# Keys and queries of the first self pair as fp32 products of the raw weights, in a transformer block on eight cores, with the order of all steps laid anew

### What does this kernel compute?

```python
h = _layernorm(x, ln1_g, ln1_b)
x = _attention(h, h, sa_wq, sa_wk, sa_wv, sa_wo, sa_bo) + x
h = _layernorm(x, ln2_g, ln2_b)
x = _attention(h, cond_emb, ca_wq, ca_wk, ca_wv, ca_wo, ca_bo) + x
h = _layernorm(x, ln3_g, ln3_b)
p = h @ ff_w1 + ff_b1
a, gate = (p[..., :D_FF], p[..., D_FF:])
h = a * jax.nn.gelu(gate, approximate=False) @ ff_w2 + ff_b2
return h + x
```

### Which lines change?

The first self pair (0) and one cross pair (10) are put among the whole pairs. Q(0), K(0, 0), K(0, 1) and Q(10) are then fp32 matmuls of the raw weights and h_full; the high and the low part of the weights of pairs 0 and 10 are no longer made. All steps stand in a new order; the number of warm-up matmuls is the same. The ends of rows with "..." are cut here.

```diff
-WHOLE_PAIRS = (8, 9, 12, 13)
+WHOLE_PAIRS = (0, 8, 9, 10, 12, 13)
...
-    do(("ring", FIRST_RING), ("warm", 13, PV_BANK), ("fill", 0), ("stats", 0), ("root", 0), ("centre", 0), ("turn", 0, 0), ("turn", 0, 1))
-    do(("warm", 6, PV_BANK), ("h_low", 0), ("split", "qk", 0), ("K_again", 0, 0), ("h_low", 1), ("split", "wv", 0), ("K_again", 0, 1), ("root", 1))
-    do(("stats", 1), ("Q", 0), ("K", 0, 0), ("centre", 1), ("load", "qk", 4), ("turn", 1, 0), ("turn", 1, 1), ("V", 0, 0), ("h_low", 2), ("h_low", 3))
-    do(("split", "qk", 1), ("V", 0, 1), ("K_low", 0, 0), ("fill", 1), ("Q_low", 0), ("K", 0, 1), ("V", 0, 2), ("V", 0, 3), ("K_low", 0, 1))
-    do(("bias", 0), ("X", 0, 0), ("X", 0, 1), ("X", 0, 4), ("X", 0, 5), ("X", 0, 2), ("X", 0, 3), ("X", 0, 6), ("X", 0, 7), ("columns", 0))
...
+    do(("ring", FIRST_RING), ("warm", 13, PV_BANK), ("fill", 0), ("stats", 0), ("root", 0), ("K_again", 0, 0), ("centre", 0), ("turn", 0, 0))
+    do(("turn", 0, 1), ("h_low", 0), ("h_low", 1), ("split", "wv", 0), ("stats", 1), ("root", 1), ("warm", 6, PV_BANK), ("centre", 1), ("Q", 0))
+    do(("K", 0, 0), ("turn", 1, 0), ("K_again", 0, 1), ("turn", 1, 1), ("V", 0, 0), ("h_low", 2), ("V", 0, 1), ("h_low", 3), ("K", 0, 1))
+    do(("K_low", 0, 0), ("V", 0, 2), ("V", 0, 3), ("Q_low", 0), ("split", "qk", 1), ("fill", 1), ("K_low", 0, 1), ("bias", 0), ("X", 0, 0))
+    do(("X", 0, 1), ("X", 0, 4), ("X", 0, 5), ("table", "Exp"), ("X", 0, 2), ("X", 0, 3), ("X", 0, 6), ("X", 0, 7), ("columns", 0), ("move", 0))
...
@@ VectorE
-                if what == "qk" and 0 < G < PAIRS:
+                if what == "qk" and G < PAIRS:
...
@@ ScalarE
-                if what == "qk" and n == 0:
-                    act.wait_ge(s_qk[0], 16)
-                    act.activation(qk_hi[:, 0, :], qk_raw[:, 0, :], ACT.Copy).then_inc(s_qk0_hi, 1)
-                elif what == "qk" and n >= PAIRS:
+                if what == "qk" and n >= PAIRS:
...
@@ GpSimd
                 if what == "qk":
-                    if G == 0:
-                        pool.wait_ge(s_qk0_hi, 1)
-                    else:
-                        pool.wait_ge(s_qk_hi, pair_splits(G) - 1)
+                    pool.wait_ge(s_qk_hi, pair_splits(G))
```

More of the change, by code:

```diff
@@ L134, in schedule @@
-    do(("cross_X", 0, 0), ("cross_X", 0, 1), ("Q", 10), ("load", "qk", 13), ("Q", 11), ("Q_low", 9), ("move", 8), ("table", "Exp"), ("cross_X", 1, 0))
-    do(("bias", 1), ("Q_low", 10), ("load", "qk", 14), ("cross_X", 1, 1), ("move", 9), ("Q_low", 11), ("cross_X", 2, 0), ("load", "qk", 15))
-    do(("cross_X", 2, 1), ("move", 10), ("cross_V", 1, 1))
+    do(("ring", FIRST_RING), ("warm", 13, PV_BANK), ("fill", 0), ("stats", 0), ("root", 0), ("K_again", 0, 0), ("centre", 0), ("turn", 0, 0))
+    do(("turn", 0, 1), ("h_low", 0), ("h_low", 1), ("split", "wv", 0), ("stats", 1), ("root", 1), ("warm", 6, PV_BANK), ("centre", 1), ("Q", 0))
@@ new lines, in schedule @@
+    do(("K", 0, 0), ("turn", 1, 0), ("K_again", 0, 1), ("turn", 1, 1), ("V", 0, 0), ("h_low", 2), ("V", 0, 1), ("h_low", 3), ("K", 0, 1))
+    do(("K_low", 0, 0), ("V", 0, 2), ("V", 0, 3), ("Q_low", 0), ("split", "qk", 1), ("fill", 1), ("K_low", 0, 1), ("bias", 0), ("X", 0, 0))
+    do(("X", 0, 1), ("X", 0, 4), ("X", 0, 5), ("table", "Exp"), ("X", 0, 2), ("X", 0, 3), ("X", 0, 6), ("X", 0, 7), ("columns", 0), ("move", 0))
+    do(("K_low", 1, 0), ("Q_low", 1), ("K_again", 1, 0), ("K", 1, 0), ("K_again", 1, 1), ("split", "wv", 1), ("Q", 1), ("load", "qk", 4))
@@ new lines, in schedule @@
+    do(("V", 0, 4), ("split", "qk", 2), ("K", 1, 1), ("K_low", 1, 1), ("load", "qk", 5))
+    do(("ring", RING), ("V", 0, 5), ("V", 0, 6), ("V", 0, 7))
+    do(("S", 0, 0), ("S", 0, 1), ("X", 1, 0), ("X", 1, 1), ("X", 1, 2), ("X", 1, 3), ("S", 0, 2), ("S", 0, 3), ("V", 1, 0), ("S", 0, 4), ("X", 1, 4))
+    do(("X", 1, 5), ("X", 1, 6), ("X", 1, 7), ("S", 0, 5), ("S", 0, 6), ("S", 0, 7), ("K", 2, 0), ("columns", 1), ("P", 0, 0), ("P", 0, 1))
+    do(("P", 0, 2), ("P", 0, 3), ("P", 0, 4), ("P", 0, 5), ("P", 0, 6), ("P", 0, 7), ("move", 1), ("K_low", 2, 0), ("D", 0), ("split", "o", 0))
@@ new lines, in schedule @@
+    do(("S", 1, 0), ("K_again", 2, 0), ("load", "qk", 6), ("split", "ctx"), ("Q", 2), ("recip", 0), ("S", 1, 1), ("S", 1, 2), ("K", 2, 1))
+    do(("Q_low", 2), ("K_again", 2, 1), ("split", "qk", 3), ("V", 1, 1), ("S", 1, 3), ("K_again", 3, 0), ("S", 1, 4), ("K_low", 2, 1), ("V", 1, 2))
+    do(("normalise", 0), ("X", 2, 0), ("X", 2, 1), ("X", 2, 2), ("X", 2, 3), ("S", 1, 5), ("S", 1, 6), ("K_low", 3, 0), ("K", 3, 0), ("S", 1, 7))
+    do(("X", 2, 4), ("X", 2, 5), ("X", 2, 6), ("X", 2, 7), ("P", 1, 0), ("P", 1, 1), ("P", 1, 2), ("P", 1, 3), ("P", 1, 4), ("P", 1, 5), ("P", 1, 6))
@@ new lines, in schedule @@
+    do(("P", 1, 7), ("D", 1), ("recip", 1), ("split", "o", 1), ("columns", 2), ("o_low", 0), ("Q_low", 3), ("move", 2), ("Q", 3), ("V", 1, 3))
+    do(("o_high", 0), ("K_again", 3, 1), ("K", 3, 1), ("V", 1, 4), ("K_low", 3, 1), ("Y", 0), ("normalise", 1), ("split", "qk", 4), ("load", "o", 5))
+    do(("S", 2, 0), ("o_high", 1), ("load", "qk", 7), ("S", 2, 1), ("S", 2, 2), ("V", 1, 5), ("S", 2, 3), ("split", "qk", 5), ("X", 3, 0))
+    do(("X", 3, 1), ("X", 3, 2), ("X", 3, 3), ("S", 2, 4), ("load", "o", 6), ("o_low", 1), ("S", 2, 5), ("V", 1, 6), ("X", 3, 4), ("X", 3, 5))
@@ new lines, in schedule @@
+    do(("X", 3, 6), ("X", 3, 7), ("S", 2, 6), ("Q_low", 4), ("Q", 4), ("S", 2, 7), ("K_low", 4, 0), ("K", 4, 0), ("columns", 3), ("K", 4, 1))
+    do(("Y", 1), ("move", 3), ("split", "qk", 6), ("K_again", 4, 0), ("load", "qk", 8), ("P", 2, 0), ("P", 2, 1), ("P", 2, 2), ("P", 2, 3))
+    do(("P", 2, 4), ("P", 2, 5), ("P", 2, 6), ("P", 2, 7), ("D", 2), ("K_low", 4, 1), ("X", 4, 0), ("X", 4, 1), ("X", 4, 2), ("X", 4, 3))
+    do(("S", 3, 0), ("S", 3, 1), ("S", 3, 2), ("V", 1, 7), ("recip", 2), ("S", 3, 3), ("normalise", 2), ("S", 3, 4), ("S", 3, 5), ("load", "o", 7))
@@ new lines, in schedule @@
+    do(("K_again", 4, 1), ("K_again", 5, 0), ("S", 3, 6), ("X", 4, 4), ("X", 4, 5), ("X", 4, 6), ("X", 4, 7), ("Y", 2), ("S", 3, 7), ("K", 5, 0))
+    do(("Q", 5), ("columns", 4), ("K", 5, 1), ("load", "qk", 9), ("Q_low", 5), ("K_low", 5, 0), ("P", 3, 0), ("P", 3, 1), ("P", 3, 2), ("P", 3, 3))
+    do(("P", 3, 4), ("P", 3, 5), ("P", 3, 6), ("P", 3, 7), ("D", 3))
+    do(("S", 4, 0), ("split", "qk", 7), ("K_low", 5, 1), ("S", 4, 1), ("move", 4), ("X", 5, 0), ("X", 5, 1), ("X", 5, 2), ("X", 5, 3), ("load", "ca_wv"))
@@ new lines, in schedule @@
+    do(("K_again", 5, 1), ("load", "ca_wk"), ("recip", 3), ("S", 4, 2), ("S", 4, 3), ("S", 4, 4), ("S", 4, 5), ("normalise", 3), ("S", 4, 6))
+    do(("X", 5, 4), ("X", 5, 5), ("X", 5, 6), ("X", 5, 7), ("K", 6, 0), ("columns", 5), ("load", "o", 8), ("K_low", 6, 0), ("S", 4, 7), ("move", 5))
+    do(("K_low", 6, 1), ("K_again", 6, 0), ("K_again", 6, 1), ("Y", 3), ("Q", 6), ("K", 6, 1), ("P", 4, 0), ("P", 4, 1), ("P", 4, 2), ("P", 4, 3))
+    do(("P", 4, 4), ("P", 4, 5), ("P", 4, 6), ("P", 4, 7), ("D", 4), ("Q_low", 6), ("split", "ca_wv", 0), ("X", 6, 0), ("X", 6, 1), ("X", 6, 2))
@@ new lines, in schedule @@
+    do(("X", 6, 3), ("recip", 4))
+    do(("S", 5, 0), ("S", 5, 1), ("S", 5, 2), ("S", 5, 3), ("S", 5, 4), ("S", 5, 5), ("normalise", 4), ("X", 6, 4), ("X", 6, 5), ("X", 6, 6))
+    do(("X", 6, 7), ("S", 5, 6), ("K", 7, 0), ("load", "qk", 10), ("S", 5, 7), ("K_low", 7, 0), ("load", "o", 9), ("Q", 7), ("add", 5, 6))
+    do(("columns", 6), ("add", 5, 7), ("Y", 4), ("K", 7, 1), ("Q_low", 7), ("move", 6), ("K_low", 7, 1), ("P", 5, 0), ("P", 5, 1), ("P", 5, 2))
+    do(("P", 5, 3), ("P", 5, 4), ("P", 5, 5), ("P", 5, 6), ("split", "ca_wv", 1), ("X", 7, 0), ("X", 7, 1), ("X", 7, 2), ("X", 7, 3), ("K_again", 7, 0))
@@ new lines, in schedule @@
+    do(("S", 6, 0), ("K_again", 7, 1), ("S", 6, 1), ("P", 5, 7), ("D", 5), ("S", 6, 2), ("load", "qk", 11), ("recip", 5), ("load", "w2"))
+    do(("normalise", 5), ("S", 6, 3), ("S", 6, 4), ("X", 7, 4), ("X", 7, 5), ("X", 7, 6), ("X", 7, 7), ("S", 6, 5), ("load", "o", 10), ("S", 6, 6))
+    do(("S", 6, 7), ("columns", 7), ("add", 6, 5), ("Y", 5), ("add", 6, 6), ("P", 6, 0), ("add", 6, 7), ("P", 6, 1), ("P", 6, 2), ("P", 6, 3))
+    do(("P", 6, 4), ("P", 6, 5), ("recip", 6), ("P", 6, 6), ("P", 6, 7), ("D", 6))
@@ new lines, in schedule @@
+    do(("S", 7, 0), ("S", 7, 1), ("S", 7, 2), ("normalise", 6), ("S", 7, 3), ("move", 7), ("S", 7, 4), ("S", 7, 5), ("S", 7, 6), ("load", "o", 11))
+    do(("S", 7, 7), ("split", "ff", 0), ("split", "ff", 1), ("table", "Sqrt"), ("split", "qk", 11), ("recip", 7), ("normalise", 7), ("cross_K", 0))
+    do(("P", 7, 0), ("P", 7, 1), ("P", 7, 2), ("P", 7, 3), ("D", 7), ("P", 7, 4), ("P", 7, 5), ("P", 7, 6), ("P", 7, 7), ("Y", 6), ("load", "w1"))
+    do(("fill_cross",), ("cross_K_low", 0), ("cross_K", 1), ("Y", 7), ("residual", 0), ("cross_K_low", 1), ("cross_K", 2), ("root", 2), ("cross_K_low", 2))
@@ new lines, in schedule @@
```

(52 more changed lines are left out.)

6 lines of the change are left out of this document (2 added, 4 removed).

### What does the profiler show before the change?

One profiled execution on the slowest core, in us unless ns is written; L12 is line 12 of the kernel. 1 busy time (PEld: TensorE's weight loads), 2 busy tenths in 40 slices (PEclk: granted clock), 3 DMA queues, 4 the chain that ended last, 5 costly groups with the idle time before them and its releaser, 6 DMA issues.

```text
span 231.1 us, 4341 instructions; the slowest of 8 cores (229.7 to 231.1 us)
## 1 busy us (share of the span) xinstructions
PE 221.2 (96%) x1484; PEld 174.5 (76%) x1484; DVE 164.7 (71%) x300; ACT 135.7 (59%) x278; POOL 125.0 (54%) x102
## 2 busy tenths in 40 slices
...
DMA packets 14404, 17.34 MB, mean 75 GB/s; under 512 B 6032, under 2 KB 9840, under 8 KB 13936
## 3 DMA queue, kind: packets, MB, share of 16 engines
...
...
## 4 chain that ended last, share of the span: by engine, by line
PE 87%; DVE 5%; DMA 3%; issue 2%; ACT 1%; POOL 1%; SPq 0%; DVEq 0%; ACTq 0%; POOLq 0%
PE psum L534 63%; PE psum L658 11%; PE psum L625 4%; PE psum L777 3%; DMA probs<-in_x 2%; PE psum L746 2%; PE psum L812 2%; PE psum L552 1%; DVE h_full L905 1%; DVE keys L940 1%; DMA queries_late<-max_cols 1%; PE psum L561 1%; DVE queries L949 1%; DVE prob_sums L976 1%; DVE max_parts L956 1%
## 5 line engine op out<-in xcount | busy, mean ns | idle before, releaser
L1146 ACT ACTIVATE probs<-psum 128x512 f32<-128x512 f32 (+1 forms) x80 | 42.6, 602 | 29.9 <-PE psum L534 29.7
L1282 POOL TENSOR_TENSOR prob_sums<-prob_sums,probs 128x512 f32<-128x512 f32 x39 | 50.1, 1286 | 7.2 <-ACT probs L1146 2.4
L956 DVE TENSOR_REDUCE max_parts<-psum 128x1 f32<-128x512 f32 x64 | 39.8, 683 | 11.7 <-PE psum L625 11.6
L534 PEld LDWEIGHTS psum<-queries,keys 128*128 128x128 f32 x256 | 32.4, 190 | 5.5 <-issue 4.5
L981 DVE RECIPROCAL recip<-psum 128x256 f32<-128x256 f32 x16 | 28.1, 1755 | 11.6 <-PE psum L534 11.5
L534 PE MATMUL psum<-queries,keys 128*128 128x256 f32 x256 | 35.6, 288 | 0.0
L1282 POOL TENSOR_TENSOR prob_sums<-probs 128x512 f32<-128x512 f32 (+1 forms) x12 | 15.4, 1285 | 30.6 <-ACT probs L1146 30.6
L534 PE MATMUL psum<-h_both,pair_wqk_hi 128*128 128x512 f32 (+1 forms) x96 | 28.5, 384 | 2.5 <-POOL pair_wqk_lo L1253 2.5
L658 PE MATMUL psum<-probs,values 128*64 128x256 f32 x256 | 29.8, 383 | 0.0
L940 DVE TENSOR_TENSOR keys<-psum,keys 64x512 fp32r<-64x512 f32 x32 | 22.0, 689 | 9.6 <-ACT keys L1101 9.2
L1101 ACT ACTIVATE keys<-psum 64x512 fp32r<-64x512 f32 x32 | 19.0, 593 | 12.1 <-PE psum L534 11.8
...
## 6 DMA issues: line engine op xcount, KB each, us to landing
...
```

The costliest lines, as they stand in the source:

```text
L534: mm = pe.matmul(out_ap, w, x, start=first and i == 0, stop=last and i == len(pairs) - 1, skip_group_check=True)
L956: dve.tensor_reduce(m_part[:, J % 2, h, t, half:half + 1], psum[:, bank_of(item), :], AX.X, ALU.max).then_inc(s_x_read, 1)
L1146: act.activation(prob(U)[0:n, :], psum[0:n, bank, :], ACT.Exp, scale=SCALE).then_inc(s_exp, 1)
L1282: pool.tensor_tensor(total, first, prob(U)[0:n], ALU.add).then_inc(s_acc, 1)
```

### What were the times without the change?

| | before |
|---|---|
| median of 3 runs | 232.47 us (232.36 to 235.32) |
| profiled execution: its time | 232.9 us |
| profiled execution: span of the slowest core | 231.1 us |
| TensorE busy, weight loads | 221.2 us, 174.5 us |
| VectorE, ScalarE, GpSimd busy | 164.7, 135.7, 125.0 us |
| granted TensorE clock of the core | 0.993 |
| chain that ended last, share of TensorE | 87% |

### Faster or slower?

Change in run time: +1.4%.

The changed kernel is slower. The ratio of its time to the kernel before is 1.0137, with a 95% interval from 1.0078 to 1.0196: about 3.2 us more than 232.47 us.

A forecast was written before the change was run, and what follows sets the result against it. TensorE was taken to bound the kernel. A 1.2 us earlier V(0, 0) against 0.57 us of longer products gave 0.6 us less, 231.9 us; small waits perhaps closed made it 231.8 us, range 229.9 to 233.6 us.

The forecast's parts named there:

- Q(0) starts about 2.4 us earlier: Start of the kernel: the 2.46 us wait for the low part of the weights goes, so Q(0) starts about 2.4 us earlier.
- Little of it reaches the end, because the second turns wait for the centring: First self pair: TensorE waits for VectorE's centring after K(0, 0); V(0, 0) comes 1.2 us earlier, guessed 0.5 us included.
- The 0.5 us allowed as a guess for a less disturbed centring: Centring on VectorE near the start: 0.5 us more gain, a guess, because GpSimd disturbs it less.
- Whole products are longer, 0.38 us for a K and 0.19 us for Q(10): K(0, 1) and Q(10) together cost 0.57 us; longer Q(0) and K(0, 0) vanish in the wait.
- The new order elsewhere moves hidden gaps both ways; none of it is priced, but it may close one or two small waits: Rest of the kernel: the order's effect left unpriced; small waits perhaps closed, moving the likeliest time from 231.9 to 231.8 us.
- The low clock that followed the wait falls on the V products: Strongest way to end slower: wait moves behind K(0, 0), low clock costs V products 1.5 us, 233.5 us; no separate chance.
- the priced terms: Whole kernel: 1.2 us gained at the start against 0.57 us for longer K(0, 1) and Q(10), 0.6 us less in sum.

### Why was the prediction wrong?

The prediction was 231.8 us, in a range from 229.9 to 233.6 us; the kernel took 236.29 us, and by the ratio 1.4% more than before. The main cause is the new order of the cross pairs: with that stretch of the old order put back and all else of the change kept, the ratio to the kernel before fell from 1.0137 to 0.9992, and with that stretch alone put into the kernel before it rose to 1.0120.

- "Q(0) starts about 2.4 us earlier": nearly. Counted from the first transposition it came 1.9 us earlier (3.64 against 5.52 us, median of the cores).
- "Little of it reaches the end, because the second turns wait for the centring": right. TensorE waited 0.5 to 2.5 us there, depending on the core, and the first V product came 0.9 us earlier, not 1.2 us. The 0.5 us allowed as a guess for a less disturbed centring were there on four cores: their four centring steps took 1.5 us in place of 2.4 us, since GpSimd's subtraction of the V weights started 0.8 us earlier. Where those weights landed late, the steps took up to 3.2 us.
- "Whole products are longer, 0.38 us for a K and 0.19 us for Q(10)": right in kind and about right in size. The first score products for the maxima came 0.7 us earlier in the changed kernel, and 0.9 us with the whole pairs in the old order, against 0.8 us by the prediction (1.2 less 0.38); with these pairs whole and the old order the cross part grew by 0.13 us, less than the cores differ among themselves (47.2 to 48.7 us). K(0, 1) itself took 0.33 us more, as worked out at the end.
- "The new order elsewhere moves hidden gaps both ways; none of it is priced, but it may close one or two small waits": this is the step that failed. The order was most of the change. In the self part it gained 0.8 us, though not by closing waits: TensorE's idle time there stayed at 0.4 us. In the cross part it cost 3.2 us, five times what the priced terms gave; 2.4 us of that are TensorE waiting.
- "The low clock that followed the wait falls on the V products": this was given as the way to end slower, at 1.5 us and thus 233.5 us (by its own sum 233.3 to 233.4 us). It does happen, on few cores, and its size was right: at the first score products a core with late V weights and a lowered clock was 1.4 to 1.5 us behind one with weights as late and full clock. It was not what made this kernel slower, since the cross part costs its 3.2 us on cores with full clock too. With the cross order put back, a core with a lowered clock is 2.3 us longer than the others, late weights included, against 0.7 us in the kernel before. Since the slowest core counts, it takes away the 0.8 us that the median core gains with the cross order put back, and the 0.3 us it gains with the old order throughout. Even without the new cross order the prediction's 231.8 us would have been met only by the executions with no such core.

How the order costs 3.2 us is shown by three small edits of the changed kernel that bring the stretch from 50.9 to 48.15 us. In the new order VectorE's low part of the output of pair 9 (two operands in SBUF) stands ahead of a reciprocal (one operand, in PSUM), just as GpSimd starts an addition: it took 1.41 us where it needs 0.42, and the maxima, reciprocals and outputs behind it came later. Swapping the two shortened the stretch by 0.9 us. Near the end GpSimd's last splits of the w1 weights came to lie over another such low part: 1.78 us where it needs 0.36. The last output products waited behind it; with GpSimd made to wait for that one instruction, it took 0.36 us and the stretch was 1.5 us shorter. With both, and the last scores placed behind an output product so that their maxima can land, the time was 232.34 us, ratio 1.0002. The third edit was not measured alone, and what lengthened TensorE's busy time by the other 0.8 us stays open.

Part of it could have been seen beforehand. The kernel before already had the hold in its trace: the low part of pair 11, of the same shape, took 0.71 us where GpSimd's subtraction (until 193.71) lay over its start at 193.27, and the centring took 2.36 us beside another subtraction. The prediction named that disturbance for the centring and did not ask which other VectorE steps the new order would lay beside GpSimd.

The Trainium skill, page "SBUF — State Buffer", sections "Who interferes with whom" and "SBUF: two separate sides", states the rule: a VectorE instruction with two SBUF inputs contends with a GpSimd instruction that reads SBUF, and whichever issues first keeps the shared ports for its whole length. By that rule, both low parts are held and reciprocals from PSUM are not; the traces agree (1.41 and 1.78 us held, 0.42 and 0.36 us free; reciprocals 1.74 to 1.76 us with and without GpSimd beside them).
